# The first four weight tiles of a mixture-of-experts block come chunk by chunk, and the first expert's number is read from DRAM

### What is the reference?

```python
E, H, I = (8, 512, 2048)          # x is (8, 512, 512)
h = gelu(einsum('bsh,bhi->bsi', x, Wi[expert_idx]) + bi[expert_idx][:, None, :], approximate=False)
o = einsum('bsi,bih->bsh', h, Wo[expert_idx]) + bo[expert_idx][:, None, :]
r = o + x
y = (r - mean(r)) * rsqrt(var(r) + 1e-12)
y = y * gamma[expert_idx][:, None, :] + beta[expert_idx][:, None, :]
# then, per batch, for the values x0, x1, x2, x3 of each group of four:
out = [x0*ct + x1*st, -x0*st + x1*ct, x2*cp + x3*sp, -x2*sp + x3*cp]
```

### What was edited?

SyncE reads the first expert's number from DRAM straight into a register. The Wi halves of the first four tiles are loaded by chunk: chunk k (128 columns, 512 bytes of a partition) of all four tiles in one transfer of 256 KB, but chunk 0 in two, that of tile 0 alone (64 KB) and that of tiles 1 to 3. Casts and subtractions go by the same pieces. TensorE sums chunks 0 and 1 of the four tiles chunk by chunk, then chunks 2 and 3 tile by tile; so all four hidden tiles are summed before the first share of the output rows, where before tile 0's share came ahead of tile 3's hidden rows. The Wo halves of the four tiles are loaded and split singly, behind that. There are 9 matmuls on zeros in place of 14. The rest of the first batch, and all other batches, are unchanged.

```diff
--- before.py
+++ after.py
@@ -15,7 +15,7 @@
 P = 128
 LN_EPS = 1e-12
 RING = 4
-WARM_UPS = 14
+WARM_UPS = 9
 LAG = 2
@@ -97,7 +97,8 @@
         residual_landed = sem("residual_landed")
         param_landed = sem("param_landed")
-        wi_landed = [sem(f"wi_landed{t}") for t in range(LAG)]
+        wi_landed = [sem(f"wi_landed{k}") for k in range(KC)]
+        first_landed = sem("first_landed")
         expert_landed = sem("expert_landed")
         bias_landed = sem("bias_landed")
         angle_landed = sem("angle_landed")
@@ -144,6 +145,9 @@
             return int(isinstance(b, int) and b == BATCHES - 1)
+        out_order = ((0,), (1, 2), (3,), ())
         def is_first(n):
             return isinstance(n, int) and n == 0
@@ -163,6 +167,8 @@
             def load_batch(b, last=False):
+                if is_first(b):
+                    sp.wait_ge(expert_landed, 16)
                 e = expert_of(b)
                 for t in range(TILES - RING):
                     if t == RING + 1:
@@ -189,23 +195,30 @@
                     sp.wait_ge(w_split, TILES * (b + 1) - RING + slot + 1)
                     load_tile(e_next, slot, slot)
+            e_first = sp.value_load(experts[0:1, 0:1], min_val=0, max_val=E - 1)
+            def load_chunk(k, first=0, count=RING, landed=None):
+                cols = slice(k * P, (k + 1) * P)
+                tiles = slice(first, first + count)
+                sp.dma_start(w_raw[:, tiles, cols],
+                             weights[e_first, tiles][:, :, cols].rearrange("t p c -> p t c")) \
+                    .then_inc(wi_landed[k] if landed is None else landed, 16)
+            def load_x(k):
+                sp.dma_start(x_raw[:, k, :], xT[0][:, k, :]).then_inc(x_landed[k], 16)
+            load_chunk(0, 0, 1, first_landed)
+            load_chunk(0, 1, RING - 1)
+            load_chunk(1)
+            load_x(2)
+            load_chunk(2)
+            load_x(3)
+            load_chunk(3)
             sp.dma_start(expert[:], experts).then_inc(expert_landed, 16)
-            sp.wait_ge(expert_landed, 16)
-            e_first = expert_of(0)
-            def load_part(t, part, landed):
-                sp.dma_start(w_raw[:, t, part], weights[e_first, t][:, part]).then_inc(landed, 16)
-            load_part(0, slice(0, WI), wi_landed[0])
-            for k in range(KC // 2, KC):
-                sp.dma_start(x_raw[:, k, :], xT[0][:, k, :]).then_inc(x_landed[k], 16)
             sp.dma_start(bias[:], biases).then_inc(bias_landed, 16)
-            for t in range(1, LAG):
-                load_part(t, slice(0, WI), wi_landed[t])
-            for t in range(LAG):
-                load_part(t, slice(WI, TILE_W), w_landed[t])
-            for slot in range(LAG, RING):
-                load_tile(e_first, slot, slot)
+            for t in range(RING):
+                sp.dma_start(w_raw[:, t, WI:], weights[e_first, t][:, WI:]).then_inc(w_landed[t], 16)
             sp.dma_start(angle[:], angles.to_broadcast([P, BATCHES * 2])).then_inc(angle_landed, 16)
             load_batch(0)
             with sp.Fori(1, BATCHES - 1) as b:
@@ -235,10 +248,7 @@
-                if is_first(b) and isinstance(t, int) and t < LAG:
-                    pe.wait_ge(wi_split, t + 1)
-                else:
-                    pe.wait_ge(w_split, TILES * b + t + 1)
+                pe.wait_ge(w_split, TILES * b + t + 1)
                 for k in range(KC):
                     if is_first(t):
@@ -249,6 +259,37 @@
                                         (x_high[:, k, :], x_low[:, k, :]), k == 0, k == KC - 1)
                 mm.then_inc(hidden_summed, 1)
+            def first_group():
+                def chunk(k, t):
+                    cols = slice(k * P, (k + 1) * P)
+                    return three_products(h_bank[:, t, :], (w_high[:, t, cols], w_low[:, t, cols]),
+                                          (x_high[:, k, :], x_low[:, k, :]), k == 0, k == KC - 1)
+                cols = slice(0, P)
+                pe.wait_ge(x_high_ready, 1)
+                pe.wait_ge(wi_high_ready, 1)
+                pe.matmul(h_bank[:, 0, :], w_high[:, 0, cols], x_high[:, 0, :], start=True, stop=False)
+                pe.wait_ge(x_split, 1)
+                pe.matmul(h_bank[:, 0, :], w_high[:, 0, cols], x_low[:, 0, :], start=False, stop=False)
+                pe.wait_ge(wi_split, 1)
+                pe.matmul(h_bank[:, 0, :], w_low[:, 0, cols], x_high[:, 0, :], start=False, stop=False)
+                for k in range(KC // 2):
+                    pe.wait_ge(x_split, k + 1)
+                    pe.wait_ge(wi_split, k + 2)
+                    for t in range(RING):
+                        if k or t:
+                            chunk(k, t)
+                for t in range(RING):
+                    for k in range(KC // 2, KC):
+                        if t == 0:
+                            pe.wait_ge(x_split, k + 1)
+                            pe.wait_ge(wi_split, k + 2)
+                        mm = chunk(k, t)
+                    mm.then_inc(hidden_summed, 1)
             def add_share(slot, s, first, last):
                 cols = slice(s * P, (s + 1) * P)
@@ -259,7 +300,7 @@
             def add_tile(b, t, slot, first=False):
                 pe.wait_ge(h_split, TILES * b + t + 1)
-                if is_first(b) and isinstance(t, int) and t < LAG:
+                if is_first(b) and isinstance(t, int) and t < RING:
                     pe.wait_ge(w_split, t + 1)
                 for s in range(SB):
@@ -277,10 +318,14 @@
                 mm.then_inc(rows_summed, 1)
             def batch(b, last=False):
-                for t in range(LAG):
-                    sum_hidden(b, t, t)
+                if is_first(b):
+                    first_group()
+                else:
+                    for t in range(LAG):
+                        sum_hidden(b, t, t)
                 for t in range(LAG, RING):
-                    sum_hidden(b, t, t)
+                    if not is_first(b):
+                        sum_hidden(b, t, t)
                     add_tile(b, t - LAG, t - LAG, first=(t == LAG))
                 with pe.Fori(1, GROUPS - 1) as g:
                     for j in range(RING):
@@ -360,7 +405,10 @@
                 e = act.value_load(expert[0:1, bass.ds(b, 1)], min_val=0, max_val=E - 1)
                 for t in range(RING):
-                    if t < LAG:
+                    if is_first(b):
+                        for ahead in out_order[t]:
+                            high_w_out(ahead)
+                    elif t < LAG:
                         high_ahead(b, 0, t)
                     activate(b, e, t, t)
                     if t >= LAG:
@@ -386,10 +434,14 @@
                     act.wait_ge(tile_used, EARLY * b + EARLY)
                     high_w(b + 1, 0, 1)
-            def high_part(t, part, landed, ready):
-                act.wait_ge(landed, 16)
-                act.copy(w_high[:, t, part], w_raw[:, t, part]).then_inc(ready, 1)
+            def high_w_in(k, first=0, count=RING, landed=None):
+                act.wait_ge(wi_landed[k] if landed is None else landed, 16)
+                tiles, cols = slice(first, first + count), slice(k * P, (k + 1) * P)
+                act.copy(w_high[:, tiles, cols], w_raw[:, tiles, cols]).then_inc(wi_high_ready, 1)
+            def high_w_out(t):
+                act.wait_ge(w_landed[t], 16)
+                act.copy(w_high[:, t, WI:], w_raw[:, t, WI:]).then_inc(w_high_ready, 1)
             for k in range(KC // 2):
                 act.dma_start(x_raw[:, k, :], xT[0][:, k, :]).then_inc(x_landed[k], 16)
@@ -397,12 +449,11 @@
             act.wait_ge(constant_ready, 1)
             act.activation(table_loader[:], minus_half[:], ACT.Gelu)
             high_x(0, range(1))
-            high_part(0, slice(0, WI), wi_landed[0], wi_high_ready)
-            high_x(0, range(1, KC))
-            for t in range(1, LAG):
-                high_part(t, slice(0, WI), wi_landed[t], wi_high_ready)
-            for t in range(LAG):
-                high_part(t, slice(WI, TILE_W), w_landed[t], w_high_ready)
+            high_w_in(0, 0, 1, first_landed)
+            high_w_in(0, 1, RING - 1)
+            for k in range(1, KC):
+                high_x(0, range(k, k + 1))
+                high_w_in(k)
             act.wait_ge(expert_landed, 16)
             act.wait_ge(bias_landed, 16)
             batch(0)
@@ -537,8 +588,11 @@
                 for group in range(GROUPS):
                     for j in range(RING):
                         t = group * RING + j
-                        if t < LAG:
+                        if t < LAG and not is_first(b):
                             low_w(b, t + LAG, (j + LAG) % RING)
+                        if t < RING and is_first(b):
+                            for ahead in out_order[t]:
+                                low_w_out(ahead)
                         low_h(b, t, j)
                         if LAG <= t < EARLY:
```

(24 more changed lines are left out.)

### Where does the old version spend its time?

One profiled execution on the slowest core, in us unless ns is written; L12 is line 12 of the kernel. 1 busy time (PEld: TensorE's weight loads), 2 busy tenths in 40 slices (PEclk: granted clock), 3 DMA queues, 4 the chain that ended last, 5 costly groups with the idle time before them and its releaser, 6 DMA issues.

```text
span 719.8 us, 9326 instructions
## 1 busy us (share of the span) xinstructions
PE 704.2 (98%) x3086; PEld 579.6 (81%) x3086; DVE 432.4 (60%) x582; ACT 328.1 (46%) x432; POOL 119.6 (17%) x156
## 2 busy tenths in 40 slices
PE   7999999999999999999999999999999999999993
PEld 4888888888888888888888888888888888888882
DVE  4433474566855578455775548655585556845658
ACT  5544454444444454444454444543454444544432
POOL 0030010002300042000410004100041000504006
PEclk9999999999999999999999999999999999999997
DMA  7524235353253533525244442534326352363201
GB/s 252 205 100 163 88 114 208 103 162 127 90 204 123 168 102 97 223 102 163 99 161 159 131 160 83 215 139 139 123 93 228 109 165 105 113 224 102 73 15 58
DMA packets 28752, 98.83 MB, mean 137 GB/s; under 512 B 3522, under 2 KB 3650, under 8 KB 27714
## 3 DMA queue, kind: packets, MB, share of 16 engines
q1 hardware_dynamic: 26210, 90.79, 37.0%
q0 software_dynamic: 2240, 7.34, 2.6%
q10 hardware_dynamic: 288, 0.52, 0.2%
HBM read 90.25 MB, written 8.39 MB: 137 GB/s over the span
## 4 chain that ended last, share of the span: by engine, by line
PE 96%; DVE 2%; DMA 1%; issue 1%; SPq 0%; ACT 0%; DVEq 0%
PE h_bank L230 16%; PE h_bank L232 16%; PE h_bank L231 16%; PE row_bank L232 16%; PE row_bank L230 16%; PE row_bank L231 16%; DMA w_raw<-weights_dram 1%; DVE stats L461 0%; DVE rows L455 0%; DVE turned_rows L581 0%; DMA expert<-experts_dram 0%; DVE result L488 0%; DVE w_low L559 0%; DVE crossed L471 0%; SPq L159 0%
## 5 line engine op out<-in xcount | busy, mean ns | idle before, releaser
L443 DVE TENSOR_TENSOR w_low<-w_raw,w_high 128x1024 fp32r<-128x1024 f32 x126 | 154.4, 1226 | 163.3 <-ACT w_high L330 163.3
L330 ACT CAST w_high<-w_raw 128x1024 fp32r<-128x1024 f32 x126 | 132.5, 1052 | 160.2 <-PE row_bank L232 159.4
L230 PE MATMUL h_bank<-x_high,w_high 128*128 128x512 f32 x512 | 200.0, 391 | 2.4 <-DVE w_low L559 2.4
L232 PE MATMUL h_bank<-x_high,w_low 128*128 128x512 f32 x512 | 199.8, 390 | 0.0
L231 PE MATMUL h_bank<-x_low,w_high 128*128 128x512 f32 x512 | 199.8, 390 | 0.0
L230 PE MATMUL row_bank<-w_high,h_high 128*128 128x512 f32 x512 | 199.2, 389 | 0.0
L231 PE MATMUL row_bank<-w_low,h_high 128*128 128x512 f32 x512 | 199.2, 389 | 0.0
L232 PE MATMUL row_bank<-w_high,h_low 128*128 128x512 f32 x512 | 199.2, 389 | 0.0
L335 ACT ACTIVATE hidden<-h_bank,bias 128x512 f32<-128x512 f32 x128 | 88.3, 690 | 201.9 <-PE h_bank L232 201.9
L448 DVE TENSOR_TENSOR h_low<-hidden,h_high 128x512 fp32r<-128x512 f32 x128 | 88.6, 692 | 108.2 <-ACT h_high L338 107.9
L230 PEld LDWEIGHTS h_bank<-x_high,w_high 128*128 128x128 f32 x512 | 96.4, 188 | 23.1 <-DVE w_low L559 3.1
(11 more groups left out here) (47 smaller groups left out, 252.8 us busy)
## 6 DMA issues: line engine op xcount, KB each, us to landing
w_raw<-weights_dram SPq DMA_DIRECT2D x126, 512.0 KB, 3.3
x_residual<-x_rows_dram SPq DMA_DIRECT2D x8, 1024.0 KB, 5.8
x_raw<-xT_dram SPq DMA_DIRECT2D x30, 256.0 KB, 5.2
out_dram<-result POOLq DMA_DIRECT2D x28, 256.0 KB, 2.4
param<-params_dram SPq DMA_DIRECT2D x8, 768.0 KB, 7.9
w_raw<-weights_dram SPq DMA_DIRECT2D x4, 256.0 KB, 5.3
out_dram<-result SPq DMA_DIRECT2D x4, 256.0 KB, 2.0
x_raw<-xT_dram ACTq DMA_DIRECT2D x2, 256.0 KB, 3.4
```

The costliest lines, as they stand in the source:

```text
L230: pe.matmul(bank, s_high, m_high, start=first, stop=False)
L232: return pe.matmul(bank, s_low, m_high, start=False, stop=last)
L330: act.copy(w_high[:, slot, :], w_raw[:, slot, :]).then_inc(w_high_ready, 1)
L443: dve.tensor_tensor(w_low[:, slot, :], w_raw[:, slot, :], as_f32(w_high[:, slot, :]), ALU.subtract).then_inc(w_split, 1)
```

### How fast was the old version?

| | |
|---|---|
| median of the runs | 720.37 us |
| the profiled execution, its time | 721.63 us |
| the profiled execution, its span | 719.8 us |
| TensorE (PE) busy | 704.2 us, 98% |
| VectorE (DVE) busy | 432.4 us, 60% |
| ScalarE (ACT) busy | 328.1 us, 46% |
| share of TensorE in the chain that ended last | 96% |
| mean granted TensorE clock | 0.991 |

### Faster or slower?

About level: a run takes 0.31% less time than it did.

The changed kernel takes 718.21 us (median of 8 runs, 717.68 to 719.44), the kernel before, run beside it, 720.59 us (8 runs, 720.18 to 721.87). The ratio is 0.9969, with a 95% interval of 0.9960 to 0.9979: faster by 0.3%, about 2.2 us.

The account below looks back on a forecast made before the run. TensorE was taken to bound the kernel from its first product to about 701 us; 4.2 (earlier start) - 1.0 (gaps) + 0.2 (clock) = 3.4 us gained, so 717.0 us, range 715.3 to 719.0.

Parts of the forecast that it names:

- The first product as the only limit of the kernel before: Start of the kernel before: the first product waits for one chain, starting at 9.6 us; the change gains 4.2 us there.
- First weight load issued at 2.3 us, by the register read: Start of the chain: taking out the experts' number transfer moves the first weight issue from 3.16 to an estimated 2.3 us.
- First 64 KB piece in 2.8 us, first product at 5.4 us: First weights: 64 KB take about 2.8 us, landing at 5.1; after the quarter-wide cast the first product starts at 5.4.
- Gaps of 1.0 us in the changed kernel: First tiles: TensorE loses 1.0 us in gaps, mostly at chunks 0 and 1, where each split follows its landing.
- Slow small transfers: First loads: 512-byte pieces move slower, so the 2 MB before chunk 3 take until 9 to 10 us, not 7 of transfer.
- tile 4: After the first four tiles: tile 4 has less lead by one tile of hidden products, and just makes it.
- The clock kept low, a gain of 0.2: Early low clock (0.66 of 5 us, costing 1.7 us): counted as kept in most of its length, a gain of 0.2.
- The sum: Whole kernel: 4.2 - 1.0 + 0.2 = 3.4 us gained, so 717.0 us; faster 0.83, within 0.2% 0.11, slower 0.06.

### Why the prediction came out as it did

The change made the kernel 0.31% faster (ratio 0.9969, interval 0.9960 to 0.9979; 718.21 us). The forecast was 717.0 us with a range of 715.3 to 719.0. The measured time is within the range, but the forecast gain of 3.4 us was 1.0 to 1.2 us too large, and one step of the reasoning was wrong.

**The main cause.** Time is gained by the order of the chunks. Four tiles' chunk 0 give TensorE twelve products for 256 KB of weights and one input chunk, where tile 0 gives twelve for 256 KB of weights and all four input chunks. With the changed kernel loaded, split and summed tile by tile and all else kept (the small first piece, the register read, the 9 warm-ups, the Wi halves ahead of the Wo halves), the kernel took 719.67 us and the ratio rose to 0.9994 (interval 0.9983 to 1.0005): 0.25 of the 0.31% were gone. Its trace shows the limit: the tenth product needs the last input chunk and starts at 10.96 us, where the changed kernel starts its 18th at 10.88. Those 8 products and 0.08 us are 1.9 us; the two spans differ by 2.0 us (717.7 and 715.7). The Wi halves first are needed for this order but brought no gain alone: the kernel before with them took 721.03 us (ratio 1.0002). The number of warm-ups was not varied in the changed kernel.

**The first product as the only limit of the kernel before: wrong.** This was the step that failed. The prediction let the kernel before wait for one chain only, that of its first product, and took 4.2 us from it; it said that a gain there could be lost again in the first tiles, but looked for such losses in the changed kernel alone. The kernel before is held by two more arrivals: the third input chunk, and tile 2, which came whole. With only the 64 KB first piece put into the kernel before, the first product started at 6.45 us instead of 9.62, and TensorE then waited 0.96 us for the input and 1.44 us for tile 2; the kernel took 720.77 us against 720.11. With 19 warm-ups in place of 14 it started products at 8.15 us at full clock, waited 1.17 us for tile 2, and took 720.28. The prediction read one profile in which tile 0 was cast late (8.23 us) and the clock was low from 10.3 to 13.7, so that TensorE came to tile 2 only at 16.8 us, when it had been split for 1.1 us, and the wait did not show. That profiled execution took 721.63 us, 1.0 us over its median.

**First weight load issued at 2.3 us, by the register read: mis-sized.** It was issued at 2.89. The register read from DRAM takes 1.06 us and, after it, 0.47 and 0.17 us in the same line. With the number again brought by way of SBUF the first load was issued at 3.02 us and the kernel took 718.40 us: the part is worth 0.2 us, less than the two runs can tell apart. In that kernel the first product even started at 5.79 us, ahead of the changed kernel's 6.21, and the lead was lost before the 28th product, which waited 0.38 us for chunk 3. The Trainium skill, "Runtime: NRT & Kernel Launch", "The ~15µs preamble/postamble breakdown", gives about 1.3 us for the runtime's own load of registers from HBM ahead of a kernel, one round trip for a few words; the trace of this read has 1.06 us for the first step and 2.05 us from the start of the line to the first load behind it.

**First 64 KB piece in 2.8 us, first product at 5.4 us: size right, start 0.8 late.** The piece took 2.9 us and was cast at 5.76; the first product started at 6.21. The gain at the start is 3.4 us against this profile of before, not 4.2, and about 1.9 us against the execution with 19 warm-ups, in which products start at 8.15 (there tile 0 was split by 7.27, and the warm-ups held TensorE). With chunk 0 in one load the changed kernel took 718.84 us (0.9980), 0.6 to 0.8 us more, with intervals that overlap; in the order of before the small piece gave nothing. So it is not shown that the piece matters, and if it does, then in the changed order only.

**Gaps of 1.0 us in the changed kernel: about right. Slow small transfers: not so.** There was one idle gap of 0.45 us, with which the fourth product started 0.85 us behind the third in place of 0.23. From the first to the 36th product the changed kernel took 15.12 - 6.21 = 8.91 us, where 35 x 0.227 us are 7.95: 1.0 us in all, 0.6 of it at this gap. With pieces of 512 bytes among them the transfers moved 268 to 410 GB/s in each microsecond from 8 to 13 us, 336 over the five, against 318 to 418 and 360 before. Chunk 3 had landed by 11.71 us, and tile 4 was never waited for.

**The clock kept low, a gain of 0.2: off in this profile.** The low stretch was gone altogether (23 products in place of 17 in the same five microseconds), worth about 1.6 us there. Over all runs it is no steady gain: two of the eight runs of the changed kernel had a mean granted clock of 0.991 and took 719.15 and 719.44 us, the six others had 0.993 or 0.995 and took 717.68 to 718.98. In the kernel before, where up to 1.2 us of it comes off the wait for tile 2, it counted for less than its length.

**The sum.** Between the two profiles the change gained 3.4 us at the first product and 1.6 us of low clock and lost about 0.9 us in the gaps, 4.1 us in all; the forecast had 3.4. Two errors ran against each other: the profile of before was 1.0 us or more longer than its median, and the low clock, counted as kept, went. That the measured time fell within the range is in part luck. Against the usual time of before the count is this. The run with 19 warm-ups, which has that time, starts its 25th product at 15.16 us; the changed kernel starts its 36th at 15.12 us. That is 11 products of 0.227 us and 0.04 us, 2.5 us, and the last products start 705.95 - 703.35 = 2.6 us apart (the medians of the two kernels 2.2 to 2.4 us). So the early stretch accounts for the gain, and between it and the last product nothing was gained or lost.

### What carries over to other kernels?

Where a pipeline starts from data still coming, list for each arrival how many products it releases, and order loads and products so that each byte releases as many as it can; pulling in the first product alone moves a wait from one place to the next. A limit that one profile does not show may stand right behind the one it shows: compare when the next inputs are ready with when they would be asked for if the first wait were gone. When the profiled execution is 1 us off the median and the change is worth 2 us, look for what the profile holds that the median run doesn't.

### What did the runs show of the hardware?

- The same loads issued at the same times land at different times: the first 256 KB, issued at 3.01 us, were cast at 5.93 us in one execution (before with 19 warm-ups) and at 7.93 in another (before with the Wi halves first), whose loads up to then were the same; issued at 3.16 us in the profile of before, they were cast at 8.23. What decides it was not found.
- Reading one number from DRAM straight into a register saved 0.12 to 0.33 us against a transfer into SBUF, a wait and a read from there: in three profiled executions the first load behind it was issued at 2.83 to 2.89 us, in five with the transfer at 3.01 to 3.16. The 64 KB piece behind it did not land sooner: it was cast at 5.76 and 5.88 us with the register read and at 5.35 and 5.36 with the transfer. Four executions do not show whether that is more than chance.
- How long TensorE's low level (1.2 GHz) lasts after the start differs from run to run. The same 14 matmuls on zeros took 5.93, 5.79 and 5.50 us in three kernels, the same 9 took 3.98, 3.73, 4.02 and 4.02 us in four. After 9 warm-ups and 0.92 us of idle time one execution ran its products at full clock from the first on; another (tile by tile, 1.00 us idle) had its first seven at the low level, and a third (chunk 0 in one load, 2.04 us idle) its first 13, 0.43 us apart. The column of the granted clock says 1.00 in that stretch, so the distance of the starts has to be read, not that column alone. The Trainium skill, "TensorE: Matmul & The Clock Gate", "What's actually happening", has the same kernel starting with 6, 11 or 14 slow matmuls in different runs; the traces agree in kind, with nearly all of the 14 warm-ups at the low level in the profile before (5.93 us) and 9 warm-ups with 13 products in the one named.
